# A last row tile and a third beta moved to GpSimd, eight unread products between row scores, and the step order redrawn, in a four-layer graph network

## What was changed

Three things change in the work. GpSimd writes the last row tile of each of the 12 turned norms (`norm` in `pool_parts`), and ScalarE writes one tile in place of two. GpSimd also adds `beta2` of the third layer to the residual (`shift_x`, once a graph, after the first layer), so that VectorE's last norm goes straight into `X` and the add behind it is gone. TensorE gets one 128 x 512 product that nobody reads ahead of each even row score from 8 to 22 (`warm`), eight in all, in steps -16 to -2. The two idle steps at the end of a layer on GpSimd are gone. The placing of early work (masks, projections, statistics and norm of graph 1) and `ORDER` are redrawn.

```diff
-QUADS_AT = (0, 4, 8, 12, 14, 15, 20, 24, 27, 32)
+QUADS_AT = (-1, 4, 8, 12, 14, 15, 20, 24, 27, 32)
...
-TOP_AT = (-5, 10, 18, 35)
-SPREAD_AFTER = (21, 21, 24, 22)
-QK_0_AT = (-21, -14)
-V_0_AT = (-9, -6)
+TOP_AT = (-5, 11, 18, 35)
+SPREAD_AFTER = (21, 21, 24, 20)
+QK_0_AT = (-23, -13)
+V_0_AT = (-9, -7)
...
-STAT_1_AT = -13
-NORM_1_AT = -9
+STAT_1_AT = -17
+NORM_1_AT = -7
...
-MASKS_0_T_AT = -9
+MASKS_0_T_AT = -15
...
+WARM_ROWS = {a: 1 for a in range(8, 24, 2)}
...
-ORDER = ("22222022202200022222002222202022220022002220200022021010111011101011011100110001",
...
+ORDER = ("22222222020002022222020020222020022202222020022022201001111011011101011101100001",
...
 def norm(s, u, src=None):                     # pool_parts
...
         nc.gpsimd.tensor_tensor(shift[:, s, :], mean_neg[:, s, :], rstd[:, s, :], ALU.mult)\
             .then_inc(shift_ready[s], 1)
+        free.wait("Y")
+        nc.gpsimd.tensor_scalar(Y[:, NT - 1, :], src[:, NT - 1, :], mv[:, s, NT - 1, 0:1], rstd[:, s, NT - 1:NT],
+                                ALU.subtract, ALU.mult).then_inc(y_ready[s], 1)
+        free.by("Y", (yT_ready[s], ND * (TURN_OF[u] + 1)))
...
+def warm(bank, n):
+    for _ in range(n):
+        nc.tensor.matmul(bank[:, :], WH[:, W_L0, 0:P], WH[:, W_L0, 0:N], start=True, stop=True)
...
-    for t in range(NT // 2, NT):              # scalar_parts, norm
+    for t in range(NT // 2, NT - 1):
...
+def shift_x(s):                               # gpsimd
+    pool.wait_ge(g2_ready, 32)
+    pool.wait_ge(y_ready[s], NT * 2)
+    nc.gpsimd.tensor_tensor(X[s][:, :, :], X[s][:, :, :],
+                            beta2_bc[:, L1N - 1, :].unsqueeze(1).to_broadcast([P, NT, D]), ALU.add)\
+        .then_inc(shifted, 1)
...
     norm(s, 3 + 2 * l)                        # gpsimd, later
-    yield from idle(2)
+    if l == 0:
+        shift_x(s)
...
     free.wait(SCORE[bank])                    # tensor, heads, rows
+    warm(SB4[bank], WARM_ROWS.get(a, 0))
...
-    last_norm(s, l).then_inc(xn_ready[s], 1)  # vector, forward, l = 2
-    dve.wait_ge(xn_ready[s], L1N + 1)
-    v.tensor_tensor(X[s][:, :, :], X[s][:, :, :], XN[s][:, :, :], ALU.add)\
-        .then_inc(xs_ready[s], 1)
+    dve.wait_ge(shifted, s + 1)
+    for t in range(NT):
+        last = v.scalar_tensor_tensor(X[s][:, t, :], XN[s][:, t, :], rstd[:, s, t:t + 1], X[s][:, t, :],
+                                      ALU.mult, ALU.add)
+    last.then_inc(xs_ready[s], 1)
```

More of the change, by code:

```diff
@@ L105 @@
 QUERY_UNIT = 16.0
-ORDER = ("22222022202200022222002222202022220022002220200022021010111011101011011100110001",
[L110 to L113, removed]
+ORDER = ("22222222020002022222020020222020022202222020022022201001111011011101011101100001",
+         "00110001011000000001011011011110101111101111011101001000010101110010101100111101",
+         "01100100001100000010000011000001101111100111110111110001111100000101010110010101",
+         "01111011100111100000000000100000000110011011101110111111111101011010010010000100",
+         "1000000001001101111110110111111111100100000110000101101101010101101011111111")
 def build(nc, x, adj, Wq, Wk, Wv, Wo, attn_w, attn_b, W1, b1, W2, b2, g1, beta1, g2, beta2,
@@ L253, in build @@
         wa_done = sem("wa_done")
+        shifted = sem("shifted")
         bounced = per_stream("bounced")
@@ L401, in idle, with pool_parts @@
                 yield
-        def pool_parts(pool):
+        def pool_parts(pool, free):
             def self_mask(s):
@@ L410, in self_mask, with norm @@
                                             channel_multiplier=1).then_inc(self_ready[s], 1)
-            def norm(s, u):
+            def norm(s, u, src=None):
                 pool.wait_ge(var_ready[s], 2 * u + 1)
@@ L483, in project_v @@
                     yield
-            return mm3, turn, h_ready, hT, to_T, to_N, project_qk, project_v
+            return warm, mm3, turn, h_ready, hT, to_T, to_N, project_qk, project_v
         def scalar_parts(act, free):
@@ L694, in heads @@
                     nc.gpsimd.tensor_copy(ident_half[:, :], ident[:, :]).then_inc(ident_ready, 1)
-                    norm(0, 0)
+                    norm(0, 0, X[0])
                     for s in range(STREAMS):
@@ L702, in heads @@
                                                     ALU.subtract).then_inc(l0_lo, 1)
-                    norm(1, 0)
+                    norm(1, 0, X[1])
                     for i in range(-ROW_LEAD, LAST_STEP):
@@ L721, in heads @@
                             yield
-                self_mask, norm = pool_parts(pool)
+                self_mask, norm = pool_parts(pool, Reader(pool))
                 def lower_x(s, n):
@@ L760, in later @@
                         yield from idle(len(tail_steps))
-                        norm(s, 2 + 2 * l)
+                        norm(s, 2 + 2 * l, XN[s])
                         yield
@@ L765, in later @@
                         norm(s, 3 + 2 * l)
-                        yield from idle(2)
-                    norm(s, 8)
+                        if l == 0:
+                            shift_x(s)
+                    norm(s, 8, X[s])
                     yield from idle(2 + len(turn_steps) + len(dense_steps) + len(tail_steps) + len(elu_steps))
-                    norm(s, 9)
+                    norm(s, 9, X[s])
                     yield from idle(2 + len(turn_steps) + 1 + len(rank1_steps) - 2 + len(tail_steps) + len(elu_steps))
@@ L776, in _ @@
                 free = Reader(pe)
-                mm3, turn, h_ready, hT, to_T, to_N, project_qk, project_v = tensor_parts(pe, free)
+                warm, mm3, turn, h_ready, hT, to_T, to_N, project_qk, project_v = tensor_parts(pe, free)
                 def heads():
```

## The computation

```python
h = relu(layernorm(x));  x = x + L0(h, adj)   # 8-head masked attention, relu, Wo
h = relu(layernorm(x));  x = x + L1(h, adj)
h = relu(layernorm(x));  x = x + L2(h, adj)   # x W + b, masked attention over h A h^T, elu
h = relu(layernorm(x));  x = x + L3(h, adj)   # masked rank-one attention, elu

def L1(x, adj):                               # three layers l = 0, 1, 2
    for l in range(3):
        si, sj = x @ attn_w[l, :d], x @ attn_w[l, d:]
        attn = softmax(mask(leaky(si[:, :, None] + sj[:, None, :] + attn_b[l])))
        h = layernorm(x + attn @ x, g1[l], beta1[l])
        ff = gelu(h @ W1[l] + b1[l]) @ W2[l] + b2[l]
        x = layernorm(h + ff, g2[l], beta2[l])
    return x
```

## The kernel as it stood

| | before |
|---|---|
| median of 3 runs | 454.79 us (454.07 to 455.47) |
| profiled execution | 454.92 us; span of its slowest core, core 2, 453.4 us |
| spans of the 8 cores | 448.5 to 453.4 us |
| busy in the span | PE 384.7 (85%), DVE 314.7 (69%), ACT 253.9 (56%), POOL 84.5 (19%) |
| chain that ended last | PE 61%, DVE 15%, ACT 12%, issue 9%, DMA 2% |
| TensorE clock granted, mean of core 2 | 0.943 of full speed |

### Its profile

One profiled execution on the slowest core, in us unless ns is written; L12 is line 12 of the kernel. 1 busy time (PEld: TensorE's weight loads), 2 busy tenths in 40 slices (PEclk: granted clock), 3 DMA queues, 4 the chain that ended last, 5 costly groups with the idle time before them and its releaser, 6 DMA issues.

```text
span 453.4 us, 7606 instructions; the slowest of 8 cores (448.5 to 453.4 us)
## 1 busy us (share of the span) xinstructions
PE 384.7 (85%) x2666; PEld 245.8 (54%) x2666; DVE 314.7 (69%) x913; ACT 253.9 (56%) x464; POOL 84.5 (19%) x112
## 2 busy tenths in 40 slices
PE   5888999999897299989598999958998995999675
PEld 4443242364246267646476656647665672757664
DVE  5797864627427855685998668599538568779767
ACT  2334456544961673536676554748555545475875
POOL 3210240433200342500323400023100101010000
PEclk9888999999999589999889999969999999799699
DMA  7357869562000045030003000000000000000002
GB/s 211 116 135 180 252 117 265 67 172 95 0 1 2 0 47 140 5 90 0 1 2 47 1 0 2 0 1 2 1 0 1 1 1 1 1 0 2 1 1 93
DMA packets 22660, 23.33 MB, mean 51 GB/s; under 512 B 7120, under 2 KB 18528, under 8 KB 22368
## 3 DMA queue, kind: packets, MB, share of 16 engines
q1 hardware_dynamic: 18288, 19.57, 15.5%
q0 software_dynamic: 4208, 3.28, 5.2%
q10 hardware_dynamic: 128, 0.02, 0.0%
HBM read 22.96 MB, written 3.15 MB: 58 GB/s over the span
## 4 chain that ended last, share of the span: by engine, by line
PE 61%; DVE 15%; ACT 12%; issue 9%; DMA 2%; POOL 0%; SPq 0%; ACTq 0%; DVEq 0%
PE Y L865 5%; PE Y L428 5%; PE Y L430 5%; PE U L428 5%; PE Y L429 5%; PE U L430 5%; PE U L429 5%; PE U L801 3%; PE G L428 3%; PE P L1026 3%; PE G L429 3%; PE G L430 3%; PE U L803 2%; DVE arena L1697 2%; PE U L440 2%
## 5 line engine op out<-in xcount | busy, mean ns | idle before, releaser
L1677 DVE TENSOR_TENSOR arena<-g_full,arena 128x512 f16<-128x512 f32 x48 | 34.7, 722 | 55.4 <-ACT g_full L1356 52.4
L1356 ACT ACTIVATE arena<-U,b_col 128x512 f16<-128x512 f32 x48 | 33.0, 687 | 63.2 <-issue 32.7
L1219 ACT ACTIVATE arena<-U 128x512 f32<-128x512 f32 x64 | 36.0, 596 | 36.0 <-PE U L803 35.4
L415 POOL TENSOR_TENSOR rstd<-ve,minus_half 128x4 f32<-128x4 f32 x20 | 20.7, 1035 | 179.6 <-DVE mean_neg L545 179.6
L428 PE MATMUL Y<-weights_hi,arena 128*128 128x256 f16 x192 | 52.3, 273 | 1.8 <-ACT arena L1356 1.7
L430 PE MATMUL Y<-weights_hi,arena 128*128 128x256 f16 x192 | 52.3, 273 | 0.0
L429 PE MATMUL Y<-weights_lo,arena 128*128 128x256 f16 x192 | 52.3, 273 | 0.0
L1026 PE MATMUL P<-ident,probs 128*128 128x128 f32 x160 | 29.3, 322 | 25.0 <-DVE arena L1624 16.2
L428 PE MATMUL G<-arena 128*128 128x256 f16 x160 | 46.9, 293 | 3.4 <-DVE arena L1720 1.7
L429 PE MATMUL G<-arena 128*128 128x256 f16 x160 | 46.5, 291 | 0.0
L430 PE MATMUL G<-arena 128*128 128x256 f16 x160 | 46.3, 290 | 0.0
(11 more groups left out here) (265 smaller groups left out, 903.8 us busy)
## 6 DMA issues: line engine op xcount, KB each, us to landing
arena<-in_L_gnn_W SPq DMA_DIRECT2D x5, 1024.0 KB, 7.1
weights_hi<-in_L_gnn_W POOLq DMA_DIRECT2D x6, 512.0 KB, 9.2
qk_parts<-arena SPq DMA_DIRECT2D x8, 256.0 KB, 5.5
arena<-qk_parts SPq DMA_DIRECT2D x12, 128.0 KB, 3.6
x<-in_x SPq DMA_DIRECT2D x2, 512.0 KB, 8.0
z<-in_adj SPq DMA_DIRECT2D x1, 1024.0 KB, 9.8
probs<-in_adj SPq DMA_DIRECT2D x1, 1024.0 KB, 6.3
mask_self<-in_L_gnn_W SPq DMA_DIRECT2D x1, 1024.0 KB, 14.1
```

Of the source, the lines that this page charges most:

```text
L1219: nc.scalar.activation(PT[:, i % (2 * HG), :], U[i % 2][:, :], ACT.Exp, scale=SCALE)\
L1356: nc.scalar.activation(dst, U[c % 2][:, :], ACT.Gelu, bias=b1_col[:, l, c:c + 1]).then_inc(g_ready[s], 1)
L1677: v.tensor_tensor(GL[:, c % 2, :], G32[:, c % 2, :], GH[:, c % 2, :], ALU.subtract)\
```

## On the chip

Run time went down by 1.7%.

The changed kernel takes 446.85 us (median of 4 runs, 446.19 to 448.0) against 454.56 us before: ratio 0.9831, 95% interval 0.9804 to 0.9858. The profiled execution took 448.0 us; its cores span 443.2 to 446.3 us, where before they spanned 448.5 to 453.4 us. The medians of the cores' spans are 443.9 and 449.8 us, 5.9 us apart, and before the slowest core stood further behind its median (3.6 us, now 2.4). One reason shows in that profile: on core 2 TensorE's granted clock was 0.84 from 381.69 to 402.44 us, and the other seven cores, at 1.00, did the same work in 17.8 us instead of 20.8.

What follows compares the result with a forecast made beforehand. The prediction took TensorE to set the span, with short holes waiting for either graph's norms. Its terms, 1.2 + 1.0 + 0.5 = 2.7 us with nothing for the order, gave 452.1 us, range 448.8 to 456.2.

Steps and rivals of the forecast that it cites:

- The order: Redrawn order of the woven work: counted as nothing in the sum, may give or take two us.
- The add of 1.22 us on the chain: VectorE's add of XN to the residual, on the chain for graph 1, is gone: counted 1.0 us.
- GpSimd's add "far ahead of its use": GpSimd's own add to the residual, about 2.7 us, lies far ahead of its use; no cost in the sum.
- a delay of the other graph's norm through GpSimd's queue: In the slower case, GpSimd's tile or 2.7 us add sits in its in-order queue ahead of the other graph's norm.
- The turned norms: With one ScalarE tile and one GpSimd tile, norms end about 0.4 us sooner; 1.2 us in all.
- The unread products: Eight TensorE products, about 0.22 us each, in 24 to 32 us may hold the clock: up to 1.5 us, counted 0.5.
- The rival for slower: GpSimd's work delays the other graph's norm, the new order opens a TensorE hole, clock falls: about 457.5 us; slower 0.2.

## Looking back

### Why the prediction was wrong

The direction was right and the size was not: 2.7 us were forecast (452.1 us) and 7.7 came. The right direction is in part luck: the moved work that the sum was built on gave 1.0 us alone, within its noise, and most of the gain needed the order, which the sum left out. The main cause of the outcome is the redrawn order together with the work made to fit it. With the new order and the old work the kernel took 449.90 us (ratio 0.9917, 3.8 us faster); with the new work and the old order 452.53 us (ratio 0.9979, 1.0 us); both give 446.85 us (ratio 0.9831). Putting the old order back under the new work costs 6.7 us, the largest of all parts.

**The order was counted as nothing.** This is the step that failed. The sum had nothing for it, which might give or take two, with no row behind either figure. It is worth 3.8 us alone and 6.7 us under the new work. Of the 6.7, 3.2 us lie in the early part: with the old placing of projections, masks and statistics put back (and the unread products left out) the kernel took 449.57 us, and the loss is in the first 155 us. From 32 to 40 us TensorE was busy for only 5.8 of the 8 us before (mean of the cores), for 4.8 with the old placing put back, and for 7.1 after. The first score product of the heads waited there for 1.3 to 2.6 us before, and with the new placing other products fill that time. This hole stood in the profile before; the prediction read only the clock of its neighbours. The other 3.5 us or so lie in the woven order; which of its moves gives them was not tested.

**The add of 1.22 us on the chain, counted 1.0.** The term is mis-sized, because two effects of opposite sign were missed. Where VectorE's add is put back, the stage from the last norm of L1 of graph 1 to the end takes 79.5 us instead of 76.7 (median over the cores), so taking it away is worth 2.8 us there: TensorE waits 1.1 us in one piece for VectorE instead of 2.4, and its granted clock stays 1.00 on all eight cores where with the longer wait it fell to 0.88 to 0.90 on all of them. Against it, GpSimd's own add of 2.34 us held VectorE's dot product of graph 1 for 2.50 us instead of 0.41, and made the middle stage 2.7 us longer. With VectorE's add back and none on GpSimd the kernel took 448.64 us, so as built the change is worth 2.0 us; with GpSimd's add started later it is worth 3.7 us (444.91 us).

**GpSimd's add "far ahead of its use" was taken to be free.** It was far ahead of its use and not free. The prediction named a delay of the other graph's norm through GpSimd's queue; what happened instead was that VectorE was held. The profile before had a sign of it, on core 2, where two VectorE tiles of a norm beside GpSimd's weight split took 2.40 us, and 0.73 us elsewhere:

```profile
185.17 4.99 POOL L682 TENSOR_TENSOR weights_lo<-arena,weights_hi 128x512 f16<-128x512 f32 x4
187.91 2.40 DVE L553 TENSOR_SCALAR y<-arena,mv,rstd 128x256 f32<-128x256 f32 x2
...
314.83 0.73 DVE L553 TENSOR_SCALAR y<-arena,mv,rstd 128x256 f32<-128x256 f32 x2
```

With the same add started during the second layer's up products the kernel took 444.91 us (ratio 0.9792), and the long dot product was gone.

**The turned norms, counted 1.2.** The sign was right. GpSimd's tile was estimated at 0.68 us from a subtraction of the same shape; it took 1.22 to 1.50 us. The turn starts 0.35 us sooner all the same (1.30 us behind the shift's end instead of 1.65), near the 0.4 foreseen, because GpSimd begins 0.5 us earlier than ScalarE did. The prediction had both begin together, and the two misses nearly cancel. With ScalarE's second tile back the kernel took 449.65 us, so the tile is worth 3.3 us, not 1.2. Behind the heads the gains are mostly of 0.2 to 0.5 us between two neighbouring norms; what makes the rest, and whether ScalarE's freed time (busy 253.9 us before, 248.4 after) has a part in it, is not shown.

**The unread products, counted 0.5.** Granted clock in 24 to 32 us rose from 0.76 to 0.90 (mean of the cores), but with the new order alone, without the products, it was already 0.82. Two kernels whose heads differ only by these products reached the end of the heads at 153.4 us without them and 153.7 us with them: no gain is seen, to about 1 us. That VectorE is busy for 7.96 of 8 us there would explain it, but no run tests that.

**The rival for slower**, a new hole of TensorE with a fall of the clock behind it, does exist: it is what the new order with the old work does behind the last norm of L1 of graph 1 (wait of 2.4 us, clock 0.82 to 0.86 on six cores). With the new order and the moved work together the wait is 1.1 us and the clock stays full.

### What to carry to other kernels

An order of woven work is priced only with the work that it was drawn for: try each part alone and both, and compare the stages at landmarks that all the kernels share, as medians over the cores; a whole-run difference of 2 us hid a gain of 2.8 to 3.3 us and a loss of 2.7. Before moving work to GpSimd, look at what VectorE runs at that moment, not only at when the result is wanted, and put it where VectorE has gaps. A wait of TensorE costs its length and sometimes a lower clock behind it, so shortening one can return more than its length: here a wait 1.3 us shorter gave back 2.8 us.

### What the runs showed of the hardware

- A VectorE dot product with two SBUF inputs took 2.50 us instead of 0.41 while GpSimd ran an add of 128 x 1024 in SBUF (2.34 us), and began just behind it. The Trainium skill, "SBUF — State Buffer", section "Who interferes with whom", says that a VectorE instruction with two SBUF inputs contends with a GpSimd instruction that reads SBUF, that their shared ports are an exclusive lock, and that issue order decides who blocks. The trace agrees: the dot product began 0.12 us after the add and ended 0.28 us after it. At the add for graph 0, which began 1.7 us ahead of a dot product, that one took 0.90 us and also ended 0.28 us after the add.
- GpSimd's scaled tile of 128 x 256 float32 (one tensor, two scalars per partition) took 1.22 us at least; VectorE's took 0.41 us and ScalarE's 0.59 us. The Trainium skill, "GPSIMD Engine Reference", section "4.1 Engine selection", calls GpSimd roughly line-rate for one-input operations. Taken as VectorE's time for the same tile, that would be an estimated 0.41 us; the measurement, three times that, decides.
- GpSimd's add took 2.34 us where it began first, and 2.85 us where it ran among VectorE's work of an up-product stage.
- TensorE's granted clock stayed 1.00 on all cores around a wait of 1.1 us. Around one of 2.4 us at the same place of the program it fell on six of eight cores with the new order alone (0.82 to 0.86 over 8.9 us) and on all eight with the new work but VectorE's add (0.88 to 0.90). The wait of 2.1 us in the kernel before, at nearly the same place, left it at 1.00. As two cores with the same wait of 2.4 us kept 1.00, the length of the wait alone doesn't decide it. With the new order alone the stretch behind took 17.0 us where the clock fell and 16.0 us where it did not.
